# A mixer and expert pass over 64 blocks: loops with register operands replaced by written-out code

**Trace summary.** One profiled execution on the slowest core, in us unless ns is written; L12 is line 12 of the kernel. 1 busy time (PEld: TensorE's weight loads), 2 busy tenths in 40 slices (PEclk: granted clock), 3 DMA queues, 4 the chain that ended last, 5 costly groups with the idle time before them and its releaser, 6 DMA issues. The chain is left out here.

```text
span 3821.7 us, 115402 instructions
## 1 busy us (share of the span) xinstructions
PE 3483.5 (91%) x29084; PEld 2807.6 (73%) x29084; DVE 3428.9 (90%) x14326; ACT 3221.1 (84%) x10376; POOL 3034.2 (79%) x3979
## 2 busy tenths in 40 slices
PE   5659999999999999999998786599999989999997
PEld 3338888888888888888886575487777777777786
DVE  8869999999999999999997886499999989999997
ACT  7869999999999999999997653488888888888886
POOL 5648888888888888888886000499999999999996
PEclk7779999999999999999999898799999999999999
DMA  8862222222222222222224799111111111111111
GB/s 252 281 211 72 73 71 80 70 74 75 74 75 74 70 80 71 77 73 72 79 71 143 280 418 369 63 48 54 48 53 48 53 48 48 51 49 52 48 49 31
DMA packets 383896, 385.01 MB, mean 101 GB/s; under 512 B 22432, under 2 KB 321440, under 8 KB 379296
## 3 DMA queue, kind: packets, MB, share of 16 engines
q1 hardware_dynamic: 383648, 382.65, 31.5%
HBM read 213.75 MB, written 168.82 MB: 100 GB/s over the span
## 5 line engine op out<-in xcount | busy, mean ns | idle before, releaser
L597 ACT ACTIVATE prob<-score,least 128x256 f32<-128x256 f32 x2048 | 1018.6, 505 | 0.1
L509 DVE CUSTOM_DVE_ANT_0 score<-psS,bias 128x256 f32<-128x256 f32 x2048 | 744.3, 420 | 51.7 <-PE psS L737 48.1
L1441 ACT ACTIVATE scaled<-psE,gate 128x128 f32<-128x128 f32 x2048 | 569.8, 382 | 139.3 <-PE psE L77 138.3
L664 PE MATMUL psT<-ident,prob 128*128 128x128 f32 x4096 | 574.8, 273 | 0.5 <-ACT probT L631 0.5
L505 DVE COPY probT<-psT 128x512 f32<-128x512 f32 x768 | 518.3, 675 | 1.3 <-PE psT L664 1.2
L75 PE MATMUL psE<-ewh,xh_m 128*128 128x512 f32 x1024 | 448.8, 438 | 57.2 <-DVE acc L1341 42.3
L664 PEld LDWEIGHTS psT<-ident,prob 128*128 128x128 f32 x4096 | 459.9, 141 | 6.4 <-issue 0.9
L1341 DVE SCALAR_TENSOR_TENSOR acc<-psE,gate,acc 128x128 f32<-128x128 f32 x1536 | 418.5, 343 | 0.0
L1221 POOL TENSOR_TENSOR t2e<-t,out_b 128x512 f32<-128x512 f32 x128 | 161.9, 1290 | 316.3 <-DVE out_b L1274 295.1
L77 PE MATMUL psE<-ewh,xl_m 128*128 128x512 f32 x1024 | 405.3, 396 | 0.0
L76 PE MATMUL psE<-ewl,xh_m 128*128 128x512 f32 x1024 | 405.3, 396 | 0.0
(11 more groups left out here) (202 smaller groups left out, 10911.5 us busy)
## 6 DMA issues: line engine op xcount, KB each, us to landing
x<-in_x SPq DMA_DIRECT2D x64, 512.0 KB, 4.4
zt_scratch<-zt SPq DMA_DIRECT2D x64, 512.0 KB, 5.0
zT<-zt_scratch SPq DMA_DIRECT2D x256, 128.0 KB, 2.4
x_t<-in_x SPq DMA_DIRECT2D x256, 128.0 KB, 2.3
t_scratch<-t SPq DMA_DIRECT2D x256, 128.0 KB, 1.8
wx_scratch<-wx SPq DMA_DIRECT2D x64, 512.0 KB, 3.5
t1b<-t_scratch SPq DMA_DIRECT2D x64, 512.0 KB, 10.0
wxb<-wx_scratch SPq DMA_DIRECT2D x32, 1024.0 KB, 14.3
```

What stands on the lines that cost most here:

```text
L509: last = dve.tensor_tensor_reduce(out=score[a][:, t, n, :], in0=psS[n][:, t * COLS:(t + 1) * COLS], in1=bias[:, t, n, :], scale=1.0, scala ...
L597: last = act.activation(prob[v][:, t, n, :], score[v][:, t, n, :], ACT.Exp, bias=least[v][:, t, n:n + 1], scale=-1.0, accum_out=total[v][: ...
L664: last = pe.transpose(psT[n % 2][:, j * COLS + t * P:j * COLS + (t + 1) * P], prob[b][:, t, n, j * P:(j + 1) * P], ident[:])
L1441: last = act.activation(scaled[t // WID][:, t % WID, e, :], psE[i][:, 1, e * P:(e + 1) * P], ACT.Identity, scale=gate[u % 2][:, t, 4 + e:5 ...
```

**Timings so far.**

| | us |
|---|---|
| time, median of 3 runs (lowest to highest) | 3827.04 (3826.47 to 3827.99) |
| time of the profiled execution | 3823.5 |
| its span in the trace | 3821.7 |
| stretch 3000 to 3300: PE, PEld busy | 279.51, 231.14 of 300 |
| stretch 3000 to 3300: DVE, ACT, POOL busy | 278.48, 253.89, 279.89 of 300 |
| stretch 3000 to 3300: granted TensorE clock | 1.00 |

**Computes.**

```python
def _L1_conv_ref(x, ln_w, ln_b, W1, b1, W2, b2, W3, b3, We, be):
    mu = jnp.mean(x, axis=-1, keepdims=True)
    var = jnp.mean(jnp.square(x - mu), axis=-1, keepdims=True)
    xn = (x - mu) * jax.lax.rsqrt(var + EPS) * ln_w + ln_b
    u = jax.nn.gelu(xn, approximate=False)
    u = _grid_mlp(u, 16, 16, W1, b1)
    u = _grid_mlp(u, 8, 8, W2, b2)
    u = _grid_mlp(u, 2, 2, W3, b3)
    return jnp.einsum('nhwc,oc->nhwo', u, We) + be

def _L1_ffn_ref(x, router_w, router_b, expert_w, expert_b):
    router_probs = jax.nn.softmax(x @ router_w + router_b, axis=-1)
    top_p, top_i = jax.lax.top_k(router_probs, K)          # K = 2 of 8
    top_p = top_p / jnp.sum(top_p, axis=-1, keepdims=True)
    expert_out = jnp.einsum('bnd,edc->bnec', x, expert_w) + expert_b
    gathered = jnp.take_along_axis(expert_out, top_i[..., None], axis=2)
    return jnp.einsum('bnk,bnkc->bnc', top_p, gathered)

# --- layer 1 ---
x = x + _L1_conv_ref(_ln_c(x), ...)
t = _to_tokens(x)
t = t + _L1_ffn_ref(_ln_t(t), ...)
```

**Change tried.** Each of the five engines' programs of `mixer_pass` no longer goes through `pipeline`: its bodies are written out for all m, so that m is a Python integer throughout and every wait and address a constant. The order of the instructions of the work, the buffers and the semaphores stay as they are. The three passes ahead of it keep their loops.

```diff
--- before.py
+++ after.py
@@ -1116,7 +1116,7 @@
             return d.rearrange("(h g n v) c -> h g n v c", h=HALVES, g=8, v=FX)
 
         t2_v, out_v = view(t2_d), view(out_d)
-        FIRST, LAST, LOOP0, LOOP1, U = -4, NM, 4, 56, 4
+        FIRST, LAST, U = -4, NM, 4
         PAIRS = TILES // 2
         flat = "p t c -> p (t c)"
 
@@ -1158,7 +1158,8 @@
                         sp.dma_start(place(out_v, m - 1, q, h), acc[q % 2][:, h * WID:(h + 1) * WID, :]
                                      ).then_inc(out_s[q % 2], 16)
 
-            pipeline(sp, body, FIRST - 1, LAST + 1, LOOP0, LOOP1, U)
+            for m in range(FIRST - 1, LAST + 1):
+                body(m, m % U)
             for u in range(2):
                 sp.wait_ge(out_s[u], 32 * NM // 2)
 
@@ -1242,7 +1243,8 @@
                 factors_e(m + 2, u + 2)
                 sum_half(m, u, 0, 2)
 
-            pipeline(pool, body, FIRST, LAST + 1, LOOP0, LOOP1, U)
+            for m in range(FIRST, LAST + 1):
+                body(m, m % U)
 
         @block.vector
         def _(dve):
@@ -1424,7 +1426,8 @@
                 aggr_e(m + 2, u + 2)
                 route(m + 1, u + 1, *(GAP, 15))
 
-            pipeline(dve, body, FIRST, LAST + 1, LOOP0, LOOP1, U)
+            for m in range(FIRST, LAST + 1):
+                body(m, m % U)
 
         @block.scalar
         def _(act):
@@ -1513,7 +1516,8 @@
                 norm_c(m + 4, u + 4)
                 tanh(m + 1, u + 1)
 
-            pipeline(act, body, FIRST, LAST + 1, LOOP0, LOOP1, U)
+            for m in range(FIRST, LAST + 1):
+                body(m, m % U)
 
         @block.tensor
         def _(pe):
@@ -1624,7 +1628,8 @@
                 experts(m, u, 3, 0, 1)
                 experts(m, u, 3, 1, 1)
 
-            pipeline(pe, body, FIRST, LAST + 1, LOOP0, LOOP1, U)
+            for m in range(FIRST, LAST + 1):
+                body(m, m % U)
 
 
 def metaformer(nc, io, out_d):
```

**Forecast.** The prediction took a ring of waits between VectorE, ScalarE and TensorE to set the time. Writing out 52 blocks gains 54 us, less 4 us for instruction fetch pauses, so 50 us: 3,777 us, range 3,768 to 3,796 us.

**Effect.** The edit saved 1.1% of the run time.

| | before | after |
|---|---|---|
| time, median, us (runs) | 3826.76 (4) | 3785.16 (4) |
| lowest to highest | 3825.6 to 3827.99 | 3782.35 to 3788.71 |
| span of the profiled execution | 3821.7 | 3782.5 |

The ratio is 0.9892, with a 95% interval of 0.9875 to 0.9909: 41.6 us faster, where 50 were forecast.

What follows compares the result with a forecast made beforehand.

Steps and rivals of the forecast that it cites:

- register arithmetic: In looped blocks 4 to 55, ahead of waits: makes a block inside a turn 0.3 us longer, 16 us in all.
- the ring of waits that sets the period: In the steady mixer and expert pass: waits between VectorE, ScalarE and TensorE set the time, with a period of one block.
- the price of a written-out block: Written-out blocks behind the loop follow each other at 60.80 / 3 = 20.27 us, with the same work in each.
- the price of a looped one: Blocks 4 to 55, between ends of `xh_m`: 1,108.1 us for 52 blocks, 21.31 us each.
- the expected 54 us: Gain over the looped blocks from writing them out: 52 x (21.31 - 20.27) = 54 us, before the deduction.
- a stand at each jump: At each return to the loop's head VectorE stands 2.93 us for nothing but issue, 13 turns or 38 us in all.
- the queues would not starve: Opposite case: written-out code starves queues, standing 2.93 us in each block; 98 us added, 3,925 us; chance of slower 0.05.
- now and then: Pauses like the 0.75 us in one written-out block ahead of the loop recur over 52 blocks; 4 us taken off the gain.

**Why the time fell by 41.6 us and not by 50.**

**The main cause, as shown.** The loop cost about 3.0 us at each of its 12 jumps back to its head, 35.9 us in all, and 0.30 us of register arithmetic in each of 52 blocks, 15.6 us. Writing out took both away, and 13 falls of TensorE's clock, which the loop did not have in these places, took back 9.8 us. Read from the two traces, in us for blocks 4 to 55:

- The jumps back: the long block in each turn of four, the one with the jump, took 23.56 where its neighbours took 20.57; 12 x 2.99 = 35.9. With VectorE's loop alone put back into the written-out kernel, VectorE still stood 2.95 us at each of 12 jumps and the kernel took 3,847.6 us, so VectorE's stand lies on the ring of waits that sets the period. TensorE and ScalarE stand there too in the looped kernel; TensorE also stood when only VectorE had a loop, so that its stand needs no jump of its own. The Trainium skill, "Runtime: NRT & Kernel Launch", section "Instruction fetch mechanics", says that instructions are fetched ahead in sequence only, and that a taken jump to a target that isn't held must wait for its fetch; the traces agree with that. Behind each of VectorE's 12 taken branches a transfer of 8 KB of instructions begins after 1.0 to 1.2 us, and the head of the loop runs 2.8 to 3.0 us behind the branch, while the branch that leaves the loop cost 0.05 us. At the one jump of a loop with 24 bodies in a turn the stand was 6.1 us.
- Register arithmetic: 20.57 against 20.27 us for a block without a jump or a fall of the clock; 52 x 0.30 = 15.6. With two turns of 24 bodies, where only one jump is left (and 128 columns in each routing matmul), looped blocks still took 20.64 us. With VectorE's loop alone put back they took 20.42. The rest can be read at ScalarE, whose `scaled` begins later behind the matmul that it waits for.
- Falls of the clock in the loop, which made four long blocks longer still: 24.36, 24.05, 24.00 and 23.85 against 23.56, together 2.0.
- Given back: 13 written-out blocks in which TensorE's clock fell to half for 3.4 us and which took 0.75 us longer, 13 x 0.75 = 9.8.

35.9 + 15.6 + 2.0 - 9.8 = 43.7, which is 1,108.1 - 1,064.4. Of these 43.7 us the whole kernel shows 41.6: behind the 52 blocks two more falls made the pass 1.6 us longer, and the rest is within the runs' spread.

ScalarE's wait in the two timelines, first of the kernel before, then of the kernel after; the matmul is the one whose end releases `scaled`:

```profile
3384.36 0.39 PE L77 MATMUL psE<-ewh,xl_m 128*128 128x512 f32 x1
...
3384.95 1.14 ACT L1441 ACTIVATE scaled<-psE,gate 128x128 f32<-128x128 f32 x4 [0.68 <-PE psE L77]
```

```profile
3395.43 0.39 PE L77 MATMUL psE<-ewh,xl_m 128*128 128x512 f32 x1
...
3395.86 1.15 ACT L1444 ACTIVATE scaled<-psE,gate 128x128 f32<-128x128 f32 x4 [0.68 <-PE psE L77]
```

From the matmul's start it is 0.59 us to `scaled` in the loop and 0.43 us written out. The code has two more waits behind that one, on `route_s` and `sum_s`; in the loop their targets are computed by register instructions. The trace of the looped kernel records two register instructions of ScalarE, at 3,384.79 and 3,384.87 us, between the matmul's end and `scaled`; the written-out kernel has none there. That fits the 0.16 us; what they cost in the whole block was not shown, as ScalarE's loop alone was not run.

**Where the prediction was right.** It took the price of a written-out block from the blocks that were written out already, 20.27 us, and the price of a looped one from the trace, 21.31 with its share of the jump. Both held: blocks without a fall of the clock after the change take 20.27 us. The split of the expected 54 us into a stand at each jump and register arithmetic was right in kind. In size it took 13 jumps and 38 us, where 13 turns have 12 jumps, 35.9 us; the 2.0 us of the loop's own clock falls, which it had not seen, made up for that by luck. It was also right that the queues would not starve in a long written-out stretch: VectorE's longest wait of that kind was 0.2 us.

**Where it was wrong.** It saw one written-out block of 21.02 us, put the extra 0.75 us down to a pause in fetching code, and took off 4 us for "now and then". The step that failed is that reading, and with it the size of the term, 9.8 us as measured instead of 4; the forecast of 3,777 us was 8 us below the 3,785.2 measured. The block contained a fall of TensorE's clock, and in the written-out kernel every third to fifth block is such a block. This is shown by the run in which the sixteen routing matmuls stream 128 columns instead of 16, into the other bank of their tile, with the rest of the written-out kernel as it is: no fall is left in the 52 blocks, none of them takes 21 us, they take 1,054.7 us together, which is the prediction's own 52 x 20.27 = 1,054, and the kernel takes 3,769.0 us. A pause for code would have stayed, as the number of instructions is the same but for three. A look at the granted clock around that one block would have told the two apart before the change.

**What stays open.** Why the fall comes in just those blocks, with the same instructions in each, was not settled. The run without falls changed the columns and the bank of the routing matmuls together, so that the columns as the cure are argued and not shown apart from the bank. Nor is it known why the 128-column matmuls make one block in each turn 0.33 us longer when the loops are there (the looped kernel with them took 3,832.0 us, beside 3,827.3 without).

**What to carry to other kernels.**

Where a part of a loop is already written out ahead of it or behind it, the trace holds the price of both forms; compare like blocks, and look at the granted clock of each block that doesn't fit before naming its cause. Removing stalls can uncover another limit: here TensorE's clock took back 10 of 54 us, and feeding its narrowest matmuls 128 columns in another bank, which cost no time of their own, won it back in the written-out kernel, while in the looped one the same edit cost 5 us. A ring of engines that is written out in part can be worse than one that is looped throughout: with VectorE alone left in its loop the kernel took 3,847.6 us, with all five 3,826.8.

**What was not expected of the hardware.**

- The jump back is dearer with a longer turn: VectorE stood 2.9 us with four bodies in a turn (601 instructions) and 6.1 us at the one jump with 24; GpSimd was back at its head in 0.2 us with 146 instructions in a turn and in 4.2 us with 851.
- A routing matmul with 16 columns takes hardly less time than one with 128: 1.70 us for sixteen of them against 1.73.
- TensorE's clock fell without TensorE standing: by the profile's records it was busy 3.29 of the 3.40 us ahead of the fall.
- One VectorE operation with both operands in SBUF took 2.59 us where a long GpSimd operation ran beside it (2.41 to 2.64 at all 12 jumps) and 1.22 us in the other blocks, where GpSimd ran operations of 128 x 8 elements. The Trainium skill, "SBUF — State Buffer", section "SBUF: two separate sides", says that such an operation and one of GpSimd exclude each other on the port pair that they share; the timeline agrees, as `xw` grew by 1.37 us where GpSimd's `scaled` still had 1.50 us to run.
- A loop of a single turn was turned into constants (110,628 instructions in the trace, 110,613 written out, 115,402 looped) and can't serve as a loop without jumps.
